# A graph network's edge kernel: group bases turned on TensorE and P split in the first steps, in a rearranged prologue

## The chip, the cores and the metric

The kernel runs on one core of a Trainium2 chip. The metric is the device time of one execution in microseconds. The engines are named as in the profile: PE (TensorE), DVE (VectorE), ACT (ScalarE), POOL (GpSimd), SP (SyncE, which here only issues DMAs).

## What is computed

3125 nodes with 128 features, 103125 edges sorted by their target node `dst`. `radial` is a smearing of the edge's distance over 50 Gaussians.

```python
radial = exp(coeff * (distances[:, None] - offsets[None, :])**2)         # 50 columns
h = silu(concat([x[src], x[dst], radial]) @ Wm1 + bm1)                   # per edge
h = silu(h @ Wm2 + bm2)
out = segment_sum(h @ Wm3 + bm3, dst, 3125)                              # per node
u = silu(concat([x, out]) @ Wu1 + bu1) @ Wu2 + bu2
u = silu(u @ Wi1 + bi1) @ Wi2 + bi2
result = layernorm(x + u)
```

## The kernel before

**Tiling.** Edges are taken in G = 101 groups of 1024, each cut into two halves of 512, so there are H = 202 steps `h`. As `dst` is sorted, the targets of a group lie in a window of 64 nodes, which begins at the group's base. The prologue computes P = x @ Wm1[0:128] and Q = x @ Wm1[128:256] for all nodes and stores both to DRAM (`p_rows`, `q_rows`). In the loop POOL gathers rows of P by `src`, 128 at a time (L547, four gathers for a step, two in one step of eight in 19 of the rounds of eight steps, where PE makes two of the four tiles itself from one-hot matrices, `sum_hot` L721 and `src_hot` L1259). PE turns the rows (L704), adds Q rows of the window and the Gaussians through one product with `left` and `feat` (L709), applies the second layer (L730) and sums over the window (L744). ACT does squares, exponentials and tanh, DVE the rest. The first four steps gather rows of `x` and not of P, so that POOL can begin at once; PE turns those in the prologue (`turn_rows` L661) and multiplies them by `w1a` in the steps.

**Slots.** Gathered rows go to eight slots, one for a step each. Step h of DVE copies the indices of half h+8 (`take_index`, L1182) right behind its first product, and that is what POOL waits for before it gathers half h+8 (`index_ready`).

**The prologue, engine by engine.** P and Q are made in NCH = 7 chunks of 512 columns (the last of 128).
- PE turns x chunk c+1 (L603), multiplies chunk c by `w1a` (L612), and behind chunk 2 adds up the groups' `wide` flags (L627). Then it turns the `src` table (L587), makes Q, turns the `dst` table behind Q chunk 3, turns two weights (L641), the first two sets of rows, computes seven `update_x` products (L658) with `fold_weights` behind the third, and turns the other two sets of rows.
- DVE casts `dst` to `dst_f`, finds each group's least and greatest target (L1094 to L1102), copies P chunks 0 and 1 from PSUM (L1107), makes the bases (L1114 to L1117), copies chunk 2, makes `rel` (L1119), copies chunks 3 to 6, then small constants, the copies of the `dst` table (L1145), `center_wi2`, four `center_x` (L1173 to L1177), `take_folded`.
- ACT copies turned x chunks (L890), with the cast of `src` to `src_f` behind chunk 2 (L894), Q chunks (L903), rounds P to `p_high` in seven pieces (L910), makes squares and exponentials of steps 0 and 1 (L923, L929), which need the `near` loads, copies two sets of turned rows (L1005), adds `bu1` to the seven `update_x` products (L915), copies the other two sets.
- SP issues the loads, then the P stores with the base row's way through DRAM between them, the first `near` loads, `b2_rhs`, the Q stores, `src_rows`, and the first two loads of `left` from `q_rows`, which need the bases and the Q stores.
- POOL gathers the 16 tiles from `x`, waits for all seven P stores, and gathers from `p_rows` to the end.

The order on each engine is that of the code. Where a group's base is to be used as an address, SP and DVE read it from `base_sb`, one row on partition 0; the bases themselves stand in one column, a group to a partition. Before, the column went to DRAM (`base_row`) and came back as a row:

```python
                if c == 1:
                    sp.wait_ge(base_done, 1)
                    sp.dma_start(base_row.rearrange("a g -> g a"), base_i[0:G, :]).then_inc(base_stored, 16)
                    sp.wait_ge(rel_done, 1)
                    sp.dma_start(rel_rows, dst_f[0:GROWS, :]).then_inc(rel_stored, 16)
                if c == 3:
                    sp.wait_ge(base_stored, 16)
                    sp.dma_start(base_sb[:, :], base_row).then_inc(base_loaded, 16)
```

Of the kernel before, what the change touches and what calls it, by code (L numbers as in the profile page):

```python
# [61 lines left out]
def gnn_kernel(nc, x, src, dst, dist, Wm1, bm1, Wm2, bm2, Wm3, bm3, Wu1, bu1, Wu2, bu2, Wi1, bi1,  # L62
# [25 lines left out]
    with ExitStack() as ctx:  # L88
# [10 lines left out]
        base_row = nc.dram_tensor("base_row", (1, G), I32).ap()  # L99
# [63 lines left out]
        base_i = sb("base_i", [P, 1], I32)  # L163
# [72 lines left out]
        base_stored = sem("base_stored")  # L236
        base_loaded = sem("base_loaded")
# [155 lines left out]
        def _(sp):  # L393
# [5 lines left out]
                         x[XB * P:(NB - 1) * P, :].rearrange("(b p) d -> p b d", p=P)).then_inc(x_loaded[2], 16)  # L399
            sp.wait_ge(pads_set, 3)  # L400
            sp.dma_start(xn[0:LASTN, NB - 1, :], x[(NB - 1) * P:N, :]).then_inc(x_loaded[2], 16)
# [30 lines left out]
            for c in range(NCH):  # L432
                store_rows(c, p_done, p_out, p_rows, p_stored)
                if c == 1:
                    sp.wait_ge(base_done, 1)
                    sp.dma_start(base_row.rearrange("a g -> g a"), base_i[0:G, :]).then_inc(base_stored, 16)
                    sp.wait_ge(rel_done, 1)
                    sp.dma_start(rel_rows, dst_f[0:GROWS, :]).then_inc(rel_stored, 16)
                if c == 3:
                    sp.wait_ge(base_stored, 16)  # L440
                    sp.dma_start(base_sb[:, :], base_row).then_inc(base_loaded, 16)
# [4 lines left out]
            for g in range(2):  # L446
                load_rel(g, g)
            sp.wait_ge(b2_loaded, 17)
# [3 lines left out]
            for c in range(NCH):  # L452
                store_rows(c, q_done, q_out, q_rows, q_stored)
            sp.wait_ge(src_done, 1)
            sp.dma_start(src_rows, src_f[0:GROWS, :]).then_inc(src_stored, 16)
            sp.wait_ge(base_loaded, 16)
# [125 lines left out]
        def _(pe):  # L582
# [35 lines left out]
            for c in range(NCH):  # L618
# [4 lines left out]
                if c == 2:  # L623

                    pe.wait_ge(pool_const, 7)
                    pe.wait_ge(wide_done, 1)
                    nc.tensor.matmul(bank[4][:, 0:1], ones_f[0:G, :], wide[0:G, 0:1], start=True, stop=True).then_inc(wide_ps, 1)  # L627
            pe.wait_ge(src_done, 1)
            turn_table(src_f, src_ps, src_col_done)
            pe.wait_ge(w1b_loaded, 16)  # L630
            pe.wait_ge(base_done, 1)
            for c in range(NCH):
                times_x(c, w1b, bank[4:6], q_ps, q_done)
                if c == 3:
                    pe.wait_ge(src_col_done, 2)
                    pe.wait_ge(rel_done, 1)
                    turn_table(dst_f, tables_ps, tables_done)
# [241 lines left out]
        def _(act):  # L879
            act.dma_start(index[:, 0:4, :].rearrange("p s t -> p (s t)"),  # L880
                          src[0:4 * HALF].rearrange("(c p) -> p c", p=P), allow_slow_non_contiguous=True).then_inc(first_index, 16)
            act.wait_ge(pads_set, 1)
# [4 lines left out]
            for c in range(NCH):  # L887
# [3 lines left out]
                if c == 2:  # L891
# [14 lines left out]

            act.wait_ge(p_done, NCH)
            for c in range(NCH):
                bs = chunk_blocks[c]
                nc.scalar.activation(p_high[:, bs.start:bs.stop, :], p_out[:, bs.start:bs.stop, :], ACT.Copy).then_inc(high_done, 1)  # L910
# [51 lines left out]
            def step(h, r, g2_next, k, n=None):  # L962
# [21 lines left out]
                if k == HOT_HALF and n is None and (loops(h) or h < SLOTS):  # L984

                    if loops(h):
# [3 lines left out]
                        .then_inc(src_b_loaded, 16)  # L990
                if n is not None and k == 0:
# [7 lines left out]
            act.wait_ge(lane_done, 2)  # L999
            for h in (0, 1):  # L1000
                squares(h, 0, h)
                gaussians(h, h)
# [7 lines left out]
            for c in range(NCH):  # L1010
                add_bu1(c)
            for h in range(2, 4):
# [56 lines left out]
        def _(dve):  # L1069
# [7 lines left out]

            nc.vector.memset(dst_i[:, REST:GROUP], FAR).then_inc(pads_set, 1)
            nc.vector.memset(src_i[:, REST:GROUP], 0).then_inc(pads_set, 1)
            nc.vector.memset(left[32:WIN, :, :], 0.0).then_inc(zeros_set, 1)  # L1080
            nc.vector.memset(xn[:, NB - 1, :], 0.0).then_inc(pads_set, 1)
# [8 lines left out]

            dve.wait_ge(dst_loaded, 32)
            dve.wait_ge(spare_rows_set, 1)
            link(nc.vector.tensor_copy(dst_f[0:G, :], dst_i[0:G, :]))
            nc.vector.tensor_reduce(least[0:G, 0:1], dst_f[0:G, 0:REST], AX.X, ALU.min)  # L1094
            nc.vector.tensor_reduce(least[0:FULL, 1:2], dst_f[0:FULL, REST:GROUP], AX.X, ALU.min)
            nc.vector.tensor_reduce(most[0:G, 0:1], dst_f[0:G, 0:REST], AX.X, ALU.max)
# [7 lines left out]
            def copy_p(c):  # L1104
                bs = chunk_blocks[c]
                dve.wait_ge(p_ps, c + 1)
                nc.vector.tensor_copy(p_out[:, bs.start:bs.stop, :],  # L1107
                                      bank[2 + c % 2][:, 0:len(bs) * D].rearrange("p (b d) -> p b d", d=D)).then_inc(p_done, 1)

            for c in range(2):  # L1110
                copy_p(c)

# [3 lines left out]
            link(nc.vector.tensor_tensor(base[0:G, 1:2], base[0:G, 0:1], base[0:G, 2:3], ALU.mult))  # L1116
            nc.vector.tensor_copy(base_i[0:G, :], base[0:G, 1:2]).then_inc(base_done, 1)  # L1117
            copy_p(2)
            nc.vector.tensor_scalar(dst_f[0:G, :], dst_f[0:G, :], base[0:G, 1:2], None, ALU.subtract).then_inc(rel_done, 1)  # L1119
            for c in range(3, NCH):  # L1120
                copy_p(c)

            dve.wait_ge(src_col_done, 2)
# [18 lines left out]
            nc.vector.tensor_copy(b2_part[:, 2, :], b2_left[:, 1, :]).then_inc(b2_loaded, 1)  # L1142
            dve.wait_ge(tables_ps, 1)
# [3 lines left out]
            dve.wait_ge(weights_loaded, 16 * 16)  # L1147
# [16 lines left out]

            def center_wi2():
                link(nc.vector.tensor_reduce(wi2_mean[:, :], wi2[:, :], AX.X, ALU.add))
# [285 lines left out]
```

## Time and profile before

| | us |
|---|---|
| median of 3 runs (lowest, highest) | 1012.68 (1011.88, 1013.32) |
| the profiled execution | 1013.98 |
| its span, first to last instruction | 1011.9 |

| engine | busy us | share of the span |
|---|---|---|
| PE | 936.5 | 93% |
| DVE | 711.6 | 70% |
| ACT | 527.5 | 52% |
| POOL | 739.8 | 73% |

The mean granted clock of PE over the span is 0.967 of full speed. A busy share is a mean over the prologue, the loop and the tail, which have different limits. What a change to the prologue is worth depends on which engine's work runs without a break from there to the end, so the stretches and the timelines are to be read before the shares.

### The profile page before, as it was taken

Reading aid. Unit: us, or ns where it says so; the run is one execution under the profiler, and the core shown is the slowest. Engines: PE = TensorE matmul, PEld = TensorE weight load, DVE = VectorE, ACT = ScalarE, POOL = GpSimd, SP = SyncE. Lnnn points to the kernel's source line nnn. Section 1 sums busy time; section 2 is a strip of 40 time slices with the busy share of each in tenths; the row PEclk is TensorE's granted clock in tenths of the full one; section 3 lists DMA queues with packets and bytes.
Section 4 is the critical chain, followed back from the end, with each engine's and each line's share of the span. In section 5 each row is a group of like instructions: output and inputs, shape, how many; then the busy total and the mean of one; then the engine's idle time right before and its main releaser. Section 6 shows DMA issues by size and latency. Waiting matters only on the chain.

```text
span 1011.9 us, 22235 instructions
## 1 busy us (share of the span) xinstructions
PE 936.5 (93%) x6132; PEld 712.2 (70%) x6132; DVE 711.6 (70%) x1738; ACT 527.5 (52%) x882; POOL 739.8 (73%) x784
## 2 busy tenths in 40 slices
PE   6599999999999999999999999999999888888885
PEld 5467777877777787687687777677677555666563
DVE  5668877787787787678678677678677555555555
ACT  2565555555555555455555455455455554655554
POOL 6477777777777777777777777777777777777772
PEclk8799999999999999999999999999999999989996
DMA  9744444344444434434434434443443333434322
GB/s 201 191 118 114 113 119 107 102 115 116 118 112 116 110 99 116 116 94 116 116 94 116 116 101 111 114 109 104 113 111 104 103 102 102 109 95 110 92 71 65
DMA packets 67544, 112.59 MB, mean 111 GB/s; under 512 B 20241, under 2 KB 43298, under 8 KB 67526
## 3 DMA queue, kind: packets, MB, share of 16 engines
q1 hardware_dynamic: 37894, 58.95, 21.1%
q0 software_dynamic: 24576, 50.38, 20.3%
q10 hardware_dynamic: 5056, 3.04, 1.5%
q8 instruction: 8, 0.13, 0.1%
q14 instruction: 10, 0.08, 0.0%
HBM read 106.51 MB, written 5.79 MB: 111 GB/s over the span
## 4 chain that ended last, share of the span: by engine, by line
PE 38%; POOL 38%; issue 14%; DMA 4%; DVE 2%; ACT 1%; POOLq 1%; DVEq 0%; SPq 0%; ACTq 0%
POOL rows L547 38%; PE bank L730 9%; PE bank L709 8%; PE bank L744 7%; PE bank L721 6%; PE bank L704 4%; PE bank L727 3%; DMA rows<-p_rows,index 1%; DMA base_row<-base_i 1%; DMA feat<-in_dst_dram 1%; PE bank L773 1%; DMA near<-rel_rows 1%; PE bank L658 1%; DVE src_hot L1259 0%; PE bank L691 0%
## 5 line engine op out<-in xcount | busy, mean ns | idle before, releaser
L547 POOL DMA_INDIRECT rows<-p_rows,index x752 | 717.4, 954 | 241.2 <-issue 217.7
L970 ACT ACTIVATE th<-bank 128x512 f32<-128x512 f32 x202 | 120.5, 596 | 388.2 <-PE bank L709 388.2
L1279 DVE SCALAR_TENSOR_TENSOR h<-th,bank 128x512 f32<-128x512 f32 x202 | 138.3, 685 | 164.7 <-ACT th L970 162.6
L730 PE MATMUL bank<-w2half,h 128*128 128x128 f32 x1612 | 238.0, 291 | 0.0
L730 PEld LDWEIGHTS bank<-w2half,h 128*128 128x128 f32 x1612 | 199.4, 194 | 47.6 <-issue 47.4
L709 PE MATMUL bank<-feat,left 128*128 128x512 f32 x404 | 213.9, 612 | 0.0
L744 PE MATMUL bank<-hot,h 128*128 128x64 f32 x1612 | 208.5, 272 | 0.0
L744 PEld LDWEIGHTS bank<-hot,h 128*128 128x128 f32 x1612 | 197.1, 193 | 0.1
L1295 DVE SCALAR_TENSOR_TENSOR h<-th,bank 128x512 f32<-128x512 f32 x202 | 137.5, 681 | 69.4 <-ACT th L980 62.2
L1259 DVE TENSOR_SCALAR src_hot<-src_b,node 128x256 fp32r<-128x256 f32 x500 | 157.6, 379 | 0.0
L704 PE MATMUL bank<-ident,rows 128*128 128x128 f32 x752 | 118.7, 279 | 41.6 <-DMA rows<-p_rows,index 41.5
L980 ACT ACTIVATE th<-bank 128x512 f32<-128x512 f32 x202 | 120.4, 596 | 53.6 <-PE bank L730 51.7
L923 ACT ACTIVATE feat<-near,offset 128x512 f32<-128x512 f32 x202 | 144.0, 713 | 5.7 <-DMA near<-rel_rows 5.7
L929 ACT ACTIVATE feat<-feat,rate 128x512 f32<-128x512 f32 x202 | 144.1, 713 | 0.1
L721 PE MATMUL bank<-src_hot,p_high 128*128 128x256 f32 x495 | 130.7, 300 | 0.2 <-DVE src_hot L1259 0.2
L727 PEld LDWEIGHTS bank<-b_rhs,ones_bf 3*128 3x128 bf16 x202 | 18.4, 91 | 155.3 <-issue 153.1
L721 PE MATMUL bank<-src_hot,p_low 128*128 128x256 f32 x495 | 122.6, 282 | 0.0
L704 PEld LDWEIGHTS bank<-ident,rows 128*128 128x128 f32 x752 | 84.4, 143 | 50.1 <-issue 42.5
L1194 DVE TENSOR_REDUCE hot_count<-hot 128x64 f32<-128x512 f32 x101 | 104.4, 1033 | 0.0
L721 PEld LDWEIGHTS bank<-src_hot,p_low 128*128 128x128 f32 x495 | 94.8, 191 | 0.0
L721 PEld LDWEIGHTS bank<-src_hot,p_high 128*128 128x128 f32 x495 | 94.2, 190 | 0.3 <-issue 0.3
L727 PE MATMUL bank<-b_rhs,ones_bf 3*128 3x512 bf16 x202 | 79.6, 394 | 0.0
(152 smaller groups left out, 569.3 us busy)
## 6 DMA issues: line engine op xcount, KB each, us to landing
near<-rel_rows SPq DMA_DIRECT2D x101, 256.0 KB
near<-in_edge_weight_dram SPq DMA_DIRECT2D x100, 200.0 KB
rows<-p_rows,index POOLq DMA_INDIRECT x752
left<-q_rows SPq DMA_DIRECT2D x101, 32.0 KB
src_b<-src_rows ACTq DMA_DIRECT2D x20, 128.0 KB
p_rows<-p_out SPq DMA_DIRECT2D x6, 256.0 KB, 4.1
q_rows<-q_out SPq DMA_DIRECT2D x6, 256.0 KB, 4.1
out_dram<-p_out SPq DMA_DIRECT2D x5, 256.0 KB, 2.3
```

The lines of the kernel that those rows point to most:

```text
L547: nc.gpsimd.indirect_dma_start(rows[:, s, j, :], None, table, bass.IndirectOffsetOnAxis(ap=index[:, s, j:j + 1], axis=0)).then_inc(gathere ...
L704: nc.tensor.matmul(ps[:, j * TILE:(j + 1) * TILE], rows[:, k, j, :], ident[:, :], is_transpose=True, start=j == 0 and not hot_tile(h, k, c ...
L709: nc.tensor.matmul(ps[:, 0:n], left[:, s, :], feat[:, s, at:at + n], start=False, stop=True, skip_group_check=True).then_inc(pre_done, 1)
L721: mm = nc.tensor.matmul(bank[7][:, HALF - HOT_COLS:HALF], table[:, part * PART + b, :], src_hot[:, part % 2, b, :], start=part == 0 and b ...
L727: nc.tensor.matmul(l2_ps[k][:, 0:tiles * D], ones_bf[0:3, :], b2_rhs[:, 0:tiles, :].rearrange("p t d -> p (t d)"), start=True, stop=True)
L730: mm = nc.tensor.matmul(l2_ps[k][:, j * D:(j + 1) * D], h1[:, k, j * TILE:(j + 1) * TILE], w2half[:, :], start=False, stop=True, skip_grou ...
L744: return nc.tensor.matmul(agg_ps[s][:, 0:WIN], h2_tile, hot[:, s, t, :], start=t == 0, stop=True, skip_group_check=True)
L923: nc.scalar.activation(feat[:, s, at:at + HALF], near[:, s, at:at + HALF], ACT.Square, bias=offset[:, :]).then_inc(square_done, 1)
L929: nc.scalar.activation(feat[:, s, at:at + HALF], feat[:, s, at:at + HALF], ACT.Exp, scale=rate[:, :])\
L1259: m = nc.vector.tensor_scalar(src_hot[:, part % 2, b, :], src_b[:, :], node[:, part * PART + b:part * PART + b + 1], None, ALU.is_equal)
L1279: nc.vector.scalar_tensor_tensor(out=h1[:, k % 2, 0:size], in0=th1[:, k % 2, 0:size], scalar=1.0, in1=pre_bank(h, k, n)[:, 0:size], op0=AL ...
L1295: nc.vector.scalar_tensor_tensor(out=h2[:, (k - 1) % 2, 0:size], in0=th2[:, (k - 1) % 2, 0:size], scalar=1.0, in1=l2_ps[(k - 1) % 2][:, 0: ...
```

## The change

- `base_row`, `base_i`, the store, the load and their semaphores are gone. PE turns the column of bases into a row of PSUM by a product with the identity (bank 5, between the P and the Q products); DVE copies it to `base_sb` behind the last P copy; PE waits for that copy before Q chunk 1.
- DVE copies P chunks 0 and 1 between the reduces instead of behind them. The first `center_x` stands ahead of the copies of the `dst` table.
- ACT casts `src` behind x chunk 5 instead of chunk 2, and does the squares and exponentials of steps 0 and 1 behind `add_bu1`. The rounding of P to `p_high` moves from the prologue into steps 0 to 4, in five pieces, and DVE's `split_p`, which takes the rest, into steps 1 to 5.
- SP stores `rel_rows` behind all P stores, and the Q stores ahead of `b2_rhs`.
- DVE clears the last x block first; SP's load into it waits for that alone (it stands at the same place), and ACT's load of `dst` waits for two clears instead of one.

```diff
@@ SP @@
             for c in range(NCH):
                 store_rows(c, p_done, p_out, p_rows, p_stored)
-                if c == 1:
-                    sp.wait_ge(base_done, 1)
-                    sp.dma_start(base_row.rearrange("a g -> g a"), base_i[0:G, :]).then_inc(base_stored, 16)
-                    sp.wait_ge(rel_done, 1)
-                    sp.dma_start(rel_rows, dst_f[0:GROWS, :]).then_inc(rel_stored, 16)
-                if c == 3:
-                    sp.wait_ge(base_stored, 16)
-                    sp.dma_start(base_sb[:, :], base_row).then_inc(base_loaded, 16)
+            sp.wait_ge(rel_done, 1)
+            sp.dma_start(rel_rows, dst_f[0:GROWS, :]).then_inc(rel_stored, 16)
...
             for g in range(2):
                 load_rel(g, g)
+            for c in range(NCH):
+                store_rows(c, q_done, q_out, q_rows, q_stored)
             sp.wait_ge(b2_loaded, 17)
...
-            for c in range(NCH):
-                store_rows(c, q_done, q_out, q_rows, q_stored)
             sp.wait_ge(src_done, 1)
             sp.dma_start(src_rows, src_f[0:GROWS, :]).then_inc(src_stored, 16)
-            sp.wait_ge(base_loaded, 16)
+            sp.wait_ge(base_turned, 1)
@@ PE @@
+            pe.wait_ge(base_done, 1)
+            nc.tensor.matmul(bank[5][0:1, 0:G], base[0:G, 1:2], ident[0:G, 0:G], start=True, stop=True)\
+                .then_inc(base_ps, 1)
             pe.wait_ge(src_done, 1)
             turn_table(src_f, src_ps, src_col_done)
             pe.wait_ge(w1b_loaded, 16)
-            pe.wait_ge(base_done, 1)
             for c in range(NCH):
+                if c == 1:
+                    pe.wait_ge(base_turned, 1)
@@ ACT @@
-            act.wait_ge(pads_set, 1)
+            act.wait_ge(pads_set, 2)
             act.dma_start(dst_i[0:FULL, :], dst_whole).then_inc(dst_loaded, 16)
...
-                if c == 2:
+                if c == NCH - 2:
                     act.wait_ge(edges_loaded, 32)
...
-            act.wait_ge(p_done, NCH)
-            for c in range(NCH):
-                bs = chunk_blocks[c]
-                nc.scalar.activation(p_high[:, bs.start:bs.stop, :], p_out[:, bs.start:bs.stop, :], ACT.Copy).then_inc(high_done, 1)
...
+                if not loops(h) and h < HOT_PARTS:
+                    bs = slice(h * PART, h * PART + PART)
+                    if h == 0:
+                        act.wait_ge(p_done, NCH)
+                    nc.scalar.activation(p_high[:, bs, :], p_out[:, bs, :], ACT.Copy).then_inc(high_done, 1)
...
-            act.wait_ge(lane_done, 2)
-            for h in (0, 1):
-                squares(h, 0, h)
-                gaussians(h, h)
             def copy_turned(h):
...
             for c in range(NCH):
                 add_bu1(c)
+            act.wait_ge(lane_done, 2)
+            for h in (0, 1):
+                squares(h, 0, h)
+                gaussians(h, h)
             for h in range(2, 4):
                 copy_turned(h)
@@ DVE @@
             link(nc.vector.tensor_copy(dst_f[0:G, :], dst_i[0:G, :]))
+            copy_p(0)
             nc.vector.tensor_reduce(least[0:G, 0:1], dst_f[0:G, 0:REST], AX.X, ALU.min)
             nc.vector.tensor_reduce(least[0:FULL, 1:2], dst_f[0:FULL, REST:GROUP], AX.X, ALU.min)
+            copy_p(1)
...
-            for c in range(2):
-                copy_p(c)
...
-            link(nc.vector.tensor_tensor(base[0:G, 1:2], base[0:G, 0:1], base[0:G, 2:3], ALU.mult))
-            nc.vector.tensor_copy(base_i[0:G, :], base[0:G, 1:2]).then_inc(base_done, 1)
+            nc.vector.tensor_tensor(base[0:G, 1:2], base[0:G, 0:1], base[0:G, 2:3], ALU.mult).then_inc(base_done, 1)
             copy_p(2)
+            dve.wait_ge(base_done, 1)
...
             for c in range(3, NCH):
                 copy_p(c)
 
+            dve.wait_ge(base_ps, 1)
+            nc.vector.tensor_copy(base_sb[:, :], bank[5][0:1, 0:G]).then_inc(base_turned, 1)
...
+            dve.wait_ge(weights_loaded, 16 * 16)
+            dve.wait_ge(xt_ps_done, NCH)
+            center_x(0, NB // 4)
             dve.wait_ge(tables_ps, 1)
...
-                dve.wait_ge(high_done, NCH)
+                dve.wait_ge(high_done, part + 1)
...
+                if not loops(h) and 1 <= h <= HOT_PARTS:
+                    split_p(h - 1)
                 if k >= SLOTS - HOT_PARTS and n is None and (loops(h) or h < SLOTS):
                     hot_src(h, r, k - (SLOTS - HOT_PARTS))
-                if not loops(h) and h < HOT_PARTS:
-                    split_p(h)
...
-            for n in range(4):
+            for n in range(1, 4):
                 center_x(NB * n // 4, NB * (n + 1) // 4)
```

## Rows read from the trace of the kernel before

**Rows 1.** Page: the last chain's shares by engine; the costliest group of instructions.
```profile
PE 38%; POOL 38%; issue 14%; DMA 4%; DVE 2%; ACT 1%; POOLq 1%; DVEq 0%; SPq 0%; ACTq 0%
...
L547 POOL DMA_INDIRECT rows<-p_rows,index x752 | 717.4, 954 | 241.2 <-issue 217.7
```

**Rows 2.** Stretches: length, busy us (count) by engine, granted clock, DMA share, GB/s.
```profile
360.00:400.00 40.00, 40.00 (x275) 30.99 (x275) 31.27 (x78) 21.19 (x36) 30.23 (x33) 1.00 0.44 117
400.00:440.00 40.00, 37.85 (x252) 28.91 (x251) 27.59 (x71) 19.70 (x33) 30.23 (x33) 0.96 0.41 106
```

**Rows 3.** Timeline of POOL: start, length, what, count, idle before and its releaser.
```profile
25.51 0.94 POOL L547 DMA_INDIRECT rows<-in_x_dram,index  x1 [0.30 <-issue]
38.60 0.95 POOL L547 DMA_INDIRECT rows<-p_rows,index  x1 [12.15 <-DMA p_rows<-p_out]
...
42.85 1.63 POOL L547 DMA_INDIRECT rows<-p_rows,index  x1 [0.30 <-issue]
...
59.80 0.94 POOL L547 DMA_INDIRECT rows<-p_rows,index  x1 [0.30 <-issue]
...
67.83 0.94 POOL L547 DMA_INDIRECT rows<-p_rows,index  x1 [0.30 <-issue]
...
984.05 0.95 POOL L547 DMA_INDIRECT rows<-p_rows,index  x1 [0.31 <-issue]
```

**Rows 4.** Timeline of DVE: the index copies for halves 8 and 10.
```profile
58.06 0.17 DVE L1182 TENSOR_SCALAR index<-src_col 128x4 int32<-128x4 int32 x1
...
63.38 0.29 DVE L1182 TENSOR_SCALAR index<-src_col 128x4 int32<-128x4 int32 x1
```

**Rows 5.** Timeline of SP's issues (start, length of the issue).
```profile
17.02 1.00 SPq L429 DMA_DIRECT2D p_rows<-p_out  x2
19.40 0.24 SPq L436 DMA_DIRECT2D base_row<-base_i  x1
...
21.79 1.60 SPq L429 DMA_DIRECT2D p_rows<-p_out  x2
...
32.80 1.66 SPq L429 DMA_DIRECT2D p_rows<-p_out  x3
...
38.84 5.28 SPq L429 DMA_DIRECT2D q_rows<-q_out  x7
...
48.49 1.29 SPq L459 DMA_DIRECT2D left<-q_rows  x2
```

**Rows 6.** Waits of SP in the first 62 us: us in total, times, longest.
```profile
SPq L441 <- DMA base_row<-base_i: 9.1, 1, 9.1
```

**Rows 7.** DMA issues from 21 to 23.6 us: KB each, median us to landing.
```profile
p_rows<-p_out SPq DMA_DIRECT2D x2, 256.0 KB, 11.6
```

**Rows 8.** Timeline of PE in the prologue.
```profile
14.66 0.63 PE L603 MATMUL bank<-ident,xn 128*128 128x128 f32 x4 [2.26 <-DMA xn<-in_x_dram]
16.47 2.04 PE L612 MATMUL bank<-w1a,xt 128*128 128x128 f32 x8 [1.18 <-DVE p_out L1107]
...
32.90 1.88 PE L658 MATMUL bank<-xt,wu1a 128*128 128x512 f32 x4
```

**Rows 9.** Timelines of DVE, then of ACT, in the prologue.
```profile
15.64 1.28 DVE L1107 COPY p_out<-bank 128x512 f32<-128x512 f32 x2
...
24.54 0.89 DVE L1107 COPY p_out<-bank 128x512 f32<-128x512 f32 x2 [0.31 <-PE bank L612]
...
33.40 0.95 DVE L1173 TENSOR_TENSOR xn<-xn,bi_all 128x768 f32<-128x768 f32 x1
...
17.57 1.06 ACT L894 ACTIVATE src_f<-feat 101x1024 f32<-101x1024 int32 x1 [6.24 <-DMA feat<-in_src_dram]
...
32.37 3.42 ACT L910 ACTIVATE p_high<-p_out 128x512 fp32r<-128x512 f32 x7
41.49 0.72 ACT L923 ACTIVATE feat<-near,offset 128x512 f32<-128x512 f32 x1 [5.70 <-DMA near<-rel_rows]
...
53.59 1.08 ACT L1005 ACTIVATE xg<-bank 128x512 f32<-128x512 f32 x2
```

## What the change is predicted to do

> **What bounds the kernel now.** I read the chain that ended last first. It names PE and POOL with 38% each [rows 1], so neither is the bound all through. The 40 us stretches separate the two: POOL's busy time is about 30.2 us in every stretch, before and after 400 us, while PE fills its stretches up to 400 us and from there on falls short of them (37.85 of 40) [rows 2]. An engine whose share never changes is waiting for nobody. The timeline of POOL confirms it: after the pause that ends at 38.60 us there are 752 gathers, the last of which starts at 984.05 us; (984.05 - 38.60) / 751 = 1.259 us from start to start, against 0.95 us for the gather and 0.30 us of issue behind it [rows 1, 3]. A few of these intervals at the beginning are longer; the gather at 42.85 us took 1.63 us [rows 3]. So the end of the kernel is **38.60 us + 751 x 1.259 us + one gather + a tail of 27 us** (984.05 + 0.95 = 985.0, span 1011.9). PE is quicker per round than POOL, works off a store of rows gathered ahead, has used it up at 400 us and then waits for POOL. A microsecond saved on PE inside the loop is worth nothing; one by which POOL's stream starts sooner is worth one.
>
> **What could hold the stream back.** Gather slots come free by DVE's L1182 (`take_index` of step h frees half h+8). For h = 8 it ends at 58.06 + 0.17 = 58.23 us and the gather that needs it starts at 59.80 us behind 0.30 us of issue: 1.27 us to spare. For h = 10 it ends at 63.67 us against a gather at 67.83 us: 3.86 us [rows 3, 4]. From there the lead grows, since PE is quicker than POOL up to 400 us [rows 2]. So the start of the loop may lag the gain of POOL by 1.27 us, not more.
>
> **Why POOL starts at 38.60 us.** It waits for all seven P stores. SP issues two of them at 17.02 us, `base_row` at 19.40 us, two more at 21.79 us, and then stands at L441 until `base_row` has landed, 9.1 us of waiting [rows 5, 6]; the last three P stores are issued from 32.80 to 34.46 us, and POOL goes 4.14 us after that. What was queued behind `base_row` was slow as well: the two P stores at 21.79 us took 11.6 us to land [rows 7].
>
> **The change, part by part.**
> 1. *`base_row`, its store, its load and the wait at L441 go.* In their place stand one matmul with 101 columns on PE, between the P and the Q products, one DVE copy of a single row (near 0.2 us, like the small copies around it) and a wait of PE before Q chunk 1. Queued behind that wait is all of Q, and ACT's `q_out` copies wait for that. It costs nothing as long as the copy, which stands right behind the last P copy, ends before PE has done Q chunk 0; by the times below it ends some 0.3 us ahead. Without that cover it costs Q 0.2 to 0.5 us, not POOL.
> 2. *P chunks 0 and 1 are copied earlier.* PE finishes turning x chunk 3 at 14.66 + 0.63 = 15.29 us and then idles 1.18 us, until DVE's copy at 15.64 us [rows 8, 9]. With the copy in front of the reduces PE goes on at 15.29 us. The reduces end 2 x 0.61 us later (with 0.2 us for the later `dst_i` load, `wide_done` is at 17.1 us), just when PE asks for it (15.29 us and up to 2.04 us for the products, 17.1 to 17.3 us [rows 8]). So the PE stream, and each P copy from chunk 2 on, is 1.2 us earlier; the last ends at 24.2 us instead of 25.43 us [rows 9]. PE is at the lower clock here, and an unbroken run may raise the clock a little sooner: up to 0.5 us more.
> 3. *The `src_f` cast moves behind chunk 5.* Its 1.06 us [rows 9] then stand between ACT's copies of x chunks 5 and 6. PE needs chunk 6 only for the last product, so I take zero; if that cover fails it is at most 1.06 us.
> 4. *SP.* Nothing now stands between P stores but the copies. Chunks 4, 5 and 6 are issued at about 23.0, 24.0 and 24.6 us, the last ends at 25.1 us (three took 1.66 us [rows 5]). With 4.14 us to land POOL starts at **29.2 us**, 9.4 us sooner. Bounds: POOL's x gathers end at 26.5 us [rows 3], so it cannot start before 26.75 us (11.85 us sooner); if landing takes 2 us longer among the loads of that time, it is 7.4 us.
> 5. *`rel_rows` goes behind the P stores*, the two distance loads with it. Without `base_row` ahead of it I give it some 5 us, so SP waits until about 30 us and `near` is there by 36 us (before, its four loads were issued right behind the P stores at 34.46 us and ACT got its data at 41.49 us [rows 5, 9]).
> 6. *The way to the loop.* Before, ACT waits for `near` until 41.49 us with PE's `update_x` products behind it. Now `add_bu1` stands ahead of the squares. The first `center_x` (3.06 us, 33.40 to 36.46 us [rows 9]) is put ahead of the table copies and, the small constants being done at about 27.4 us, pushes them back by some 0.5 us, to 31.5 us. PE then turns weights and rows to 32.6 us; `update_x` costs 1.88 us for two chunks at full clock [rows 8], with the fold 7 us; `add_bu1` ends at 39.3 us; squares and gaussians 2.75 us; the copies of turned rows 1.1 us. The loop starts at 43.1 us instead of 54.7 us (the copies from 53.59 us end there [rows 9]). The Q stores begin at 31 us, take 5.28 us to issue and are awaited 4.3 us later as before (48.49 against 44.12 us [rows 5]); with `b2_rhs` and `src_rows` now behind them SP reads `left` at 40.3 us, so it is there at 43 to 44.5 us. The loop starts 10.5 to 11.6 us sooner. DVE still has three `center_x` to do and ends at about 44.9 us, before the first tanh at 45.3 us.
> 7. *P split in the first steps.* 3.42 us of ACT [rows 9] leave the prologue, where ACT was waiting for `near` anyway, and come back as five pieces of about 0.7 us in steps 0 to 4. Each stands behind the step's tanh, so the index of h = 8 is not delayed; later ones by at most 3.5 us in sum, against a lead of 3.86 us and more plus the 1 to 2 us that the loop gains over POOL.
>
> **Sum.** min(9.4, 11 + 1.27) = 9.4 us: POOL's own start decides. The profiled execution took 1013.98 us (span 1011.9 us); it becomes 1004.6 us. The median of the three runs is 1012.68 us, so I predict **1003.3 us**.
>
> **Rivals.**
> - *A, the loop's start binds.* If `near`, `left` or the weights come so late that the loop starts only 5 us sooner, POOL waits at h = 8 and the gain is 5 + 1.27 = 6.3 us: 1006.4 us. For it: a whole series of waits on one queue. Against it: a reserve of some 2.5 us. 9%.
> - *B, the slow landing was not `base_row`'s doing.* The stores at 21.79 us took 11.6 us; if the last store at 24.6 us does so too, POOL starts at 36.2 us and the gain is 2.4 us: 1010.3 us. Against it: those before and after it land in about 4 us. 5%. Beside this, the Trainium skill (DMA: Bandwidth & Descriptors, "Why a DMA increments its semaphore by 16 and not by 1") has a DMA use the largest number of engines up to 16 that divides its slowest dimension, which for the 101 rows of `base_i` is one engine; the trace's 11.6 us agree, no row names the engine.
> - *C, gathers slow down beside DVE.* In the prologue one gather took 1.63 us while `center_x` ran, others beside the same work 0.95 us. If all 11 between 29 and 43 us took 1.63 us, that is 7.5 us, and the gain falls to 2 us: 1010.7 us; with 3 to 6 of them 1006 to 1008 us. 5%. The Trainium skill (GPSIMD Engine Reference, "8. Key points") says that GpSimd shares its SBUF interfaces with VectorE and contends with DVE instructions that have two SBUF inputs; by the trace that is true of at most some.
> - *D, slower.* The stream's pace itself worsens, by other DMA and DVE work falling beside each gather. It decides from 9.4 / 751 = 12.5 ns per gather (1.0% of 1.259 us), and from 15.2 ns the kernel is more than 2 us slower: 1015 us. Against it: the share of 30.2 us is the same in stretches with quite different neighbours [rows 2]. 3%.
>
> **How the numbers follow.** The forecast has 78%, with 1002.0 to 1004.8 us as its own range (0.5 us clock, 1 us landing). The range reaches down to 1001.2 us (POOL right behind its x gathers) and up to 1007.0 us, which takes in A and the mild half of C. A change of 0.2% (2.0 us) is about what a measurement of this kernel can tell from none. Faster: the forecast, A, most of C and half of B, 0.92; same 0.05; slower 0.03.
>
> **What would show it.** POOL's first gather of `p_rows` at 28.7 to 30.2 us and the last at about 974.6 us, with a pace of 1.259 us; no wait of SP between P stores; PE idle before its first product of x chunk 3 gone; first `th` on ACT near 45 us; PE waiting for rows from before 400 us on. It is wrong if POOL shows idle time for DVE's index at h = 8 to 12 (A), if P stores take over 6 us to land (B), or if gathers over 1.4 us crowd before 45 us (C).

## Result, and the profile after

| | before | after |
|---|---|---|
| median of 4 runs, us | 1012.28 | 1001.55 |
| lowest, highest | 1011.4, 1013.32 | 1000.0, 1001.79 |
| profiled execution, its span | 1013.98, 1011.9 | 1001.47, 999.3 |

The ratio is 0.989, with a 95% interval of 0.9873 to 0.9908: 9.3 to 12.9 us less, by the medians 10.7 us. The forecast was 9.4 us less, which is the small end of this interval, and the profiled pair differs by 12.5 us. The median of 1001.55 us lies within the outer range of 1001.2 to 1007.0 us, but below the forecast's own range of 1002.0 to 1004.8 us. So the sign and the mechanism stand, and 1 to 3 us have to be explained.

POOL first. The timeline of POOL after the change (start, length, idle before and its releaser), to be laid beside [rows 3]:

```profile
25.17 0.94 POOL L540 DMA_INDIRECT rows<-in_x_dram,index  x1 [0.30 <-issue]
28.34 0.94 POOL L540 DMA_INDIRECT rows<-p_rows,index  x1 [2.22 <-DMA p_rows<-p_out]
29.58 1.64 POOL L540 DMA_INDIRECT rows<-p_rows,index  x1 [0.30 <-issue]
...
36.52 1.49 POOL L540 DMA_INDIRECT rows<-p_rows,index  x1 [0.30 <-issue]
...
39.57 1.63 POOL L540 DMA_INDIRECT rows<-p_rows,index  x1 [0.30 <-issue]
...
50.23 0.94 POOL L540 DMA_INDIRECT rows<-p_rows,index  x1 [0.30 <-issue]
...
971.37 0.95 POOL L540 DMA_INDIRECT rows<-p_rows,index  x1 [0.30 <-issue]
```

Its pause is 2.22 us instead of 12.15 us. The first gather of `p_rows` is 10.26 us sooner (28.34 against 38.60), the seventeenth, which needs the index of half 8, 9.57 us (50.23 against 59.80), the last 12.68 us (971.37 against 984.05). Between the first and the last lie 943.03 us, that is 1.2557 us a gather against 1.2589 us.

SP, to be laid beside [rows 5]: seven P stores without a wait for anything but the copies, then the rest.

```profile
17.00 7.62 SPq L428 DMA_DIRECT2D p_rows<-p_out  x7
24.66 1.17 SPq L434 DMA_DIRECT2D rel_rows<-dst_f  x1
...
28.79 1.19 SPq L422 DMA_DIRECT2D near<-rel_rows  x2
30.03 7.24 SPq L428 DMA_DIRECT2D q_rows<-q_out  x7
...
42.64 1.28 SPq L452 DMA_DIRECT2D left<-q_rows  x2
```

The last P store is issued by 24.62 us, and POOL goes 3.72 us later. The way to the loop on PE and ACT, then DVE's index for half 8, to be laid beside [rows 4, 8, 9]:

```profile
15.03 1.09 PE L596 MATMUL bank<-ident,xn 128*128 128x128 f32 x4 [3.76 <-DMA xn<-in_x_dram]
15.91 1.92 PE L605 MATMUL bank<-w1a,xt 128*128 128x128 f32 x8
...
36.22 3.18 PE L655 MATMUL bank<-xt,wu1a 128*128 128x512 f32 x8
39.23 1.04 PE L664 MATMUL bank<-ident,rows 128*128 128x128 f32 x8
43.91 1.95 PE L688 MATMUL bank<-xg,w1a 128*128 128x512 f32 x2 [3.64 <-ACT xg L998]
45.65 1.91 PE L706 MATMUL bank<-feat,left 128*128 128x512 f32 x2
...
40.04 0.72 ACT L915 ACTIVATE feat<-near,offset 128x512 f32<-128x512 f32 x1
...
47.60 0.60 ACT L962 ACTIVATE th<-bank 128x512 f32<-128x512 f32 x1 [3.74 <-PE bank L706]
...
48.91 0.17 DVE L1182 TENSOR_SCALAR index<-src_col 128x4 int32<-128x4 int32 x1
```

`near` is there when ACT comes for it at 40.04 us, PE's long pause in `update_x` is gone, and its first product of x chunk 3 follows the turning at once. But PE idles 3.64 us ahead of step 0, and its first two pairs of products there take 1.95 and 1.91 us; at the upper clock the same pairs took 1.12 and 1.10 us (`e6_warm` below). The stretches show it (length, busy us of PE, granted clock, DMA share, GB/s):

```profile
39.00:43.00 4.00, 1.27 (x11) 1.00 0.58 178
43.00:46.00 3.00, 2.09 (x3) 0.68 0.37 94
46.00:50.00 4.00, 4.00 (x11) 0.81 0.58 163
```

The index of half 8 ends at 49.08 us, and the gather that needs it starts at 50.23 us, 1.15 us later; before it was 1.57 us. Not all of that is to spare. In each of the four profiled runs below in which POOL does wait for this index (`e1_again`, `e3_turn_only`, `e5_no_center`, `e11_split`) the gather starts 0.79 us behind the end of the copy. So the reserve is 0.36 us, and it was 0.78 us before, where the prediction counted 1.27 us.

### The profile page after: what moved, and what is told of

It reads as the page before. It is cut to its first block, busy times and chain, and to the rows that moved or that the text cites. A ratio compares the mean times of both kernels' runs of the same rounds, so it can differ in the third digit from the quotient of the medians.

```text
span 999.3 us, 22236 instructions
## 1 busy us (share of the span) xinstructions
PE 933.7 (93%) x6134; PEld 710.8 (71%) x6134; DVE 711.2 (71%) x1738; ACT 526.6 (53%) x880; POOL 737.3 (74%) x784
## 4 chain that ended last, share of the span: by engine, by line
PE 52%; POOL 28%; issue 11%; DMA 4%; DVE 2%; ACT 1%; DVEq 0%; POOLq 0%; SPq 0%; ACTq 0%
POOL rows L540 28%; PE bank L727 12%; PE bank L706 10%; PE bank L741 9%; PE bank L718 8%; PE bank L701 5%; PE bank L724 4%; DMA rows<-p_rows,index 3%; DMA xn<-in_x_dram 1%; PE bank L770 1%; PE bank L605 1%; PE bank L655 0%; PE bank L688 0%; DVE src_hot L1259 0%; PE bank L791 0%
```

## Experiments

Each kernel is the changed one with the edit shown, `e3_turn_only` the one before. Where a few microseconds decide I read the kernel's timeline of POOL as well as its time, as the run-to-run spread of the time is 1 to 3 us. Run beside the first four of these, the kernel before had a median of 1013.21 us.

### The changed kernel again

> The changed kernel once more, unaltered. Theory: its time follows POOL's stream, so the first gather of p_rows falls at 28.3 us (within 0.5 us), the seventeenth at 50.2 us, and the time is 1001 to 1002 us. The gap between the changed kernel's pace (1.2557 us from gather to gather) and the one before (1.2589 us) is either chance from run to run, then this run may show anything from 1.255 to 1.260 us, or it belongs to the program, then it shows 1.2557 us again.

Median 1003.0 us (1001.6 to 1004.5), ratio 0.9895 (0.9873 to 0.9916). The median is above the 1001 to 1002 us expected. POOL starts at 28.16 us, as expected. The seventeenth gather is at 49.86 us, near the 50.2 us expected, but for another reason: only two gathers ahead of it are slow here (1.50 us each), so POOL comes sooner and has to wait for the index. DVE's copy for half 8, then the gather that needs it and the last gather:

```profile
48.81 0.26 DVE L1182 TENSOR_SCALAR index<-src_col 128x4 int32<-128x4 int32 x1
...
49.86 0.95 POOL L540 DMA_INDIRECT rows<-p_rows,index  x1 [0.78 <-DVE index L1182]
...
974.54 0.95 POOL L540 DMA_INDIRECT rows<-p_rows,index  x1 [0.30 <-issue]
```

POOL idles 0.78 us, 0.48 us beyond its usual issue: in this run of the very same kernel the start of the loop binds.

(974.54 - 28.16) / 751 = 1.2602 us a gather, more than before the change. So the quicker pace of the first profiled run is not the program's. Between the two runs of this one kernel lie 3.36 us over 751 intervals. The wait for the index is 0.48 us of it. About 1.9 us come from the short gathers, whose mean is 0.9462 us here and 0.9438 us there, and about 1.0 us from slow ones, as 39 gathers took 0.98 us or more here and 29 there. Over the profiled runs of all the kernels here, which is not one program, the pace lies between 1.2535 and 1.2602 us, 5.0 us for 751 intervals.

### The bases' way through DRAM put back

```diff
                 store_rows(c, p_done, p_out, p_rows, p_stored)
+                if c == 1:
+                    sp.wait_ge(base_copied, 1)
+                    sp.dma_start(base_row.rearrange("a g -> g a"), base_i[0:G, :]).then_inc(base_stored, 16)
+                if c == 3:
+                    sp.wait_ge(base_stored, 16)
+                    sp.dma_start(base_sb[:, :], base_row).then_inc(base_turned, 16)
```

> The changed kernel with the bases' way through DRAM put back (store behind P chunk 1, wait and load behind chunk 3), and nothing else of the change undone. Theory (SP's wait for the base row decides): the last P store is issued at about 33.5 us, POOL starts at 37.3 to 38 us and the kernel takes 9 to 10 us longer, 1010.5 to 1011.5 us. Rival (the rearranged order of DVE and PE carries a good part of the gain): POOL starts by 34 us and it takes under 6 us more.

1011.62 us, ratio 0.9983 (0.9971 to 0.9996). SP and POOL:

```profile
32.77 1.60 SPq L432 DMA_DIRECT2D p_rows<-p_out  x3
...
37.09 0.95 POOL L550 DMA_INDIRECT rows<-p_rows,index  x1 [10.66 <-DMA p_rows<-p_out]
```

The last P store ends its issue at 34.37 us and POOL starts 8.75 us later than in the changed kernel; all but 1.6 us (0.4 to 2.9) of the gain is gone with this one part. The rest of the change is nearly worthless alone, as it stands behind the same wait.

### Only the bases turned, all else as before

```diff
-                    sp.wait_ge(base_done, 1)
-                    sp.dma_start(base_row.rearrange("a g -> g a"), base_i[0:G, :]).then_inc(base_stored, 16)
...
-                if c == 3:
-                    sp.wait_ge(base_stored, 16)
-                    sp.dma_start(base_sb[:, :], base_row).then_inc(base_loaded, 16)
```

(PE's product, DVE's copy and their waits are added as in the change.)

> The kernel before with the bases turned on PE alone; every other order is that of before. Theory: POOL starts at about 29.9 us, but the loop starts at about 49 us, so that the index for half 8 comes at 52.5 us and POOL waits for it by 1.5 to 2 us; the gain on the kernel before is 6.5 to 7.5 us (1005 to 1006 us). Rival (the loop's start is not a bound): no wait of POOL there, a gain of 8.7 us or more.

1006.35 us, ratio 0.993 (0.991 to 0.995), 6.9 us less than before. POOL starts at 30.43 us. DVE's index copy for half 8, then POOL:

```profile
52.98 0.16 DVE L1183 TENSOR_SCALAR index<-src_col 128x4 int32<-128x4 int32 x1
...
51.13 0.94 POOL L542 DMA_INDIRECT rows<-p_rows,index  x1 [0.30 <-issue]
53.93 1.35 POOL L542 DMA_INDIRECT rows<-p_rows,index  x1 [1.85 <-DVE index L1183]
```

The index of half 8 ends at 53.14 us; POOL idles 1.85 us, 1.55 us beyond its usual issue. The index comes 5.09 us sooner than before (53.14 against 58.23 us), the gather that needs it 5.87 us sooner (53.93 against 59.80 us): the difference is the reserve of 0.78 us. The loop's start binds here, and the rearranged order buys two things: 2.1 us of POOL's start (30.43 against 28.34 us) and the removal of this wait.

### The slow store with nobody waiting for it

```diff
+                if c == 1:
+                    sp.wait_ge(base_copied, 1)
+                    sp.dma_start(base_row.rearrange("a g -> g a"), base_i[0:G, :]).then_inc(base_stored, 16)
```

(awaited only at the end of the kernel; the bases are turned on PE.)

> The changed kernel with the column of bases also stored to DRAM behind P chunk 1, element by element as before, and nobody waiting for it until the end. It takes the store's backlog apart from SP's wait. Theory (what is queued behind that store lands late): P stores land only when it does, POOL starts at 32 to 34 us, the kernel takes 4 to 5.5 us longer, 1005.5 to 1007 us. Rival (only SP's wait did harm): POOL starts at 28.3 to 28.8 us and the time is that of the changed kernel.

1009.83 us, ratio 0.9973 (0.996 to 0.9987). SP's issues, POOL's first gather, and the landing of the last P store:

```profile
19.40 9.84 SPq L432 DMA_DIRECT2D p_rows<-p_out  x5
29.29 2.97 SPq L441 DMA_DIRECT2D rel_rows<-dst_f  x1
```
```profile
36.91 0.94 POOL L548 DMA_INDIRECT rows<-p_rows,index  x1 [10.36 <-DMA p_rows<-p_out]
```
```profile
p_rows<-p_out SPq DMA_DIRECT2D x1, 64.0 KB, 11.7
```

POOL starts at 36.91 us, as late as with the wait (37.09 us). I had expected 32 to 34 us. So SP's wait, which the profile of before shows with 9.1 us [rows 6], is hardly a cost of its own: the five P stores queued behind the store of 404 bytes land 5.8 to 11.7 us after their issue, the later the longer, against 2.9 to 4.3 us for all seven in `e1_again`, and the issues themselves grow longer (9.84 us for five). By the medians this kernel is 1.8 us quicker than the one with the wait, but the intervals of the two overlap. From this, taking only the wait away, and leaving the store in its place, would have gained little; that was not tried on the kernel before.

### The same store over 112 rows

```diff
-                    sp.dma_start(base_row.rearrange("a g -> g a"), base_i[0:G, :]).then_inc(base_stored, 16)
+                    sp.dma_start(base_row.rearrange("a g -> g a"), base_i[0:GROWS, :]).then_inc(base_stored, 16)
```

> e4_store_only with a column of 112 instead of 101 elements stored, still 4 bytes each and nobody waiting. Theory (a DMA over 101 rows, a prime number, goes to a single DMA engine, whose queue then holds up its share of everything behind; 112 rows are spread over sixteen, as the Trainium skill has it in DMA: Bandwidth & Descriptors, on the number of engines): the P stores land in about 4 us, POOL starts at 28.3 to 29.5 us, the time is that of the changed kernel, 1001 to 1003 us. Rival (4-byte writes to DRAM are slow however they are spread): POOL starts at 34 us or later, as with 101.

1007.22 us, ratio 0.9944 (0.9923 to 0.9965), POOL's start at 33.33 us. That is between the two: 3.6 us sooner than with 101 rows, 5.0 us later than without the store. The number of rows matters, but it isn't all of the cost. By the rule of the Trainium skill (DMA: Bandwidth & Descriptors, "Why a DMA increments its semaphore by 16 and not by 1"), the largest divisor up to 16, 101 rows go to one DMA engine and 112 rows to sixteen; POOL's start moves in the direction that this would give, and no row here names the engines. Why 112 rows still cost 5.0 us is open: SP's issue of the last P store alone took 5.41 us, and this is one profiled run (the intervals of the two ratios just touch). ACT also stood between two Q copies for something that the trace calls remote, but the last P copy had ended before that, at 22.71 us, so this did not hold up the P stores.

```profile
27.83 1.08 ACT L908 ACTIVATE q_out<-bank 128x512 f32<-128x512 f32 x2 [3.00 <-remote]
```

### POOL's start made late alone

```diff
             pool.wait_ge(p_stored, 16 * NCH)
+            pool.wait_ge(rel_loaded[1], 16)
```

> The changed kernel, in which POOL waits ahead of its first gather of p_rows for the second load of near from rel_rows too (issued by 30 us). Nothing else is later. Theory (the end follows POOL's start one to one): POOL starts at 33 to 35 us, its 17th gather and its last one move by the same amount, the kernel takes as much longer, 4.5 to 6.5 us, 1006.5 to 1008.5 us. Rival (PE's rows gathered ahead take up a late start): under 3 us longer, or a smaller shift at the last gather than at the first.

1008.6 us, ratio 0.9957 (0.9944 to 0.997).

```profile
34.51 1.35 POOL L540 DMA_INDIRECT rows<-p_rows,index  x1 [8.35 <-DMA near<-rel_rows]
...
978.53 0.95 POOL L540 DMA_INDIRECT rows<-p_rows,index  x1 [0.30 <-issue]
```

The start is 6.2 to 6.4 us later than in the two runs of the changed kernel, the last gather 4.0 to 7.2 us, the spread of the pace being in it; the median is 5.6 to 7.1 us more. So the rows that POOL has gathered ahead take up nothing that these runs can tell.

### P rounded in the prologue

```diff
+            act.wait_ge(p_done, NCH)
+            for part in range(HOT_PARTS):
+                bs = slice(part * PART, part * PART + PART)
+                nc.scalar.activation(p_high[:, bs, :], p_out[:, bs, :], ACT.Copy).then_inc(high_done, 1)
             def add_bu1(c):
```

(and the five pieces in the steps are gone.)

> The changed kernel with the rounding of P put back into the prologue, ahead of the copies of turned rows (five pieces, 3.4 us of ACT). Theory: ACT is on the way to the loop now, the index for half 8 comes 2 to 2.6 us later, at 51.3 us, and POOL waits for it for 1.2 to 2 us beyond its usual 0.3 us; the kernel takes 1.2 to 2 us longer by POOL's timeline. Rival (the piece was free in the prologue, as it was before): nothing moves.

1003.01 us, ratio 0.9904 (0.9887 to 0.992). The expected wait isn't there: the index of half 8 ends at 48.76 us, sooner than in the changed kernel. The reason is in what came before. In this run Q was done at 29.39 us instead of 31.31 us, since PE was at the upper clock sooner (granted clock 1.00 from 14 to 20 us, 0.50 in the changed kernel). From the last Q copy to the squares it is 10.33 us (29.39 to 39.72) against 8.73 us (31.31 to 40.04): the pieces cost 1.6 us of the way to the loop, and luck with the clock paid for them. Of the 3.24 us that they take, half was cover that the prologue still had. The time doesn't tell the two apart.

### center_x left out

The kernel leaves the centring of x and its bias out; its time is read without that part.

```diff
-            center_x(0, NB // 4)
...
-            for n in range(1, 4):
-                center_x(NB * n // 4, NB * (n + 1) // 4)
```

> The changed kernel with all four center_x left out, so x is neither given its bias nor centred before it is added. Theory (a gather that starts while DVE runs an operation with two SBUF inputs stands still until that operation ends): none of the gathers ahead of the loop takes over 1.1 us, against three of 1.49 to 1.64 us, and the sixteenth starts 20 x no more than 0.1 us off 15 x 1.25 = 18.8 us behind the first, 1.9 us sooner than in the changed kernel. The index of half 8 then binds: POOL waits about 1 us there, and the kernel gains 1 to 1.5 us by POOL's timeline. Rival (the slow gathers are the DMA's): still two or three over 1.4 us.

POOL in the 16 us from 27 to 43 us, without `center_x` and then in the changed kernel (busy, mean ns):

```profile
L540 POOL DMA_INDIRECT rows<-p_rows,index x12 | 11.3, 944 | 4.8 <-issue 3.4 <-DMA p_rows<-p_out 1.4
```
```profile
L540 POOL DMA_INDIRECT rows<-p_rows,index x11 | 12.3, 1119 | 5.3 <-issue 3.0 <-DMA p_rows<-p_out 2.2
```

None of these gathers takes over 0.95 us. The sixteenth starts 18.73 us behind the first, against 20.65 us. The gain is lost at once, as the index then binds:

```profile
46.76 0.94 POOL L540 DMA_INDIRECT rows<-p_rows,index  x1 [0.30 <-issue]
49.23 0.94 POOL L540 DMA_INDIRECT rows<-p_rows,index  x1 [1.52 <-DVE index L1181]
```

Time 1001.68 us, ratio 0.9886 (0.987 to 0.9903): not told apart from the changed kernel.

### PE kept busy ahead of step 0

```diff
             for h in range(2, 4):
                 turn_rows(h)
+            pe.wait_ge(p_done, NCH)
+            for n in range(4):
+                nc.tensor.matmul(bank[2 + n % 2][:, :], w1a[:, :], xt[:, 0:HALF], start=True, stop=True)
```

> The changed kernel with four more products of 512 columns on PE, of no use, in its 3.6 us of idle time ahead of step 0 (they write banks 2 and 3). Theory (the loop's start is not the bound by about 0.9 us, but close to it): PE stays at the upper clock, the index of half 8 comes 1.5 to 1.8 us sooner, POOL's 17th gather is where it was (50.2 us, or 49.9 us) and the time does not move beyond chance. Rival (the loop's start counts): the time falls by 1.5 us or more.

```profile
43.00:46.00 3.00, 1.93 (x5) 1.00 0.35 93
...
43.69 1.12 PE L691 MATMUL bank<-xg,w1a 128*128 128x512 f32 x2 [0.20 <-ACT xg L1001]
45.69 1.10 PE L709 MATMUL bank<-feat,left 128*128 128x512 f32 x2 [0.88 <-DMA left<-q_rows]
```

The clock stays up and the first product takes 1.12 us, but PE then waits 0.88 us for `left`. The index of half 8 ends at 48.46 us, 0.6 us sooner, not 1.5 to 1.8. POOL's seventeenth gather is at 50.02 us, as before, and the time 1002.44 us, ratio 0.9897 (0.9881 to 0.9914), is not told apart from the changed kernel's. Beside the first profiled run of the changed kernel, where the start of the loop didn't bind by 0.36 us, a sooner loop buys nothing; in its repeat, where it bound, 0.48 us were to be had, too little for the time to show.

### center_x in small pieces, with and without the busy PE

```diff
-                link(nc.vector.tensor_tensor(xb, xb, bi2_all[:, :].rearrange("p (a d) -> p a d", a=1)
-                                             .broadcast_to([P, b1 - b0, D]), ALU.add))
+                for a, b in parts:
+                    m = nc.vector.tensor_tensor(xn[:, a:b, :], xn[:, a:b, :],
+                                                bi2_all[:, :].rearrange("p (a d) -> p a d", a=1).broadcast_to([P, b - a, D]), ALU.add)
+                link(m)
```

(two blocks a piece, the subtraction likewise.)

> e6 with center_x's additions and subtractions cut into pieces of 256 columns, nothing left out. Theory (a gather that starts within a two-input operation waits for the end of that operation alone): no gather ahead of the loop takes over 1.3 us, POOL's 17th gather comes at 48.5 to 49 us instead of 50.2 us, and since the index comes early too the kernel gains 1 to 1.7 us on the changed one. Rival (the gather waits for the whole row of operations, or for DMA): gathers of 1.5 us and more as before, no gain.

> The changed kernel with center_x's additions and subtractions in pieces of 256 columns, without the added products on PE. Theory (a gather that starts within a two-input operation stands until it ends): the 17th gather is 20.2 to 20.8 us behind the first (21.7 to 21.9 us in the changed kernel), unless the index of half 8 binds, which at about 49.1 us is just in time for a first gather at 28.3 us; then POOL waits about 0.5 us there. The time is 0.5 to 1.5 us less, within what such runs can hardly tell.

No gather of `p_rows` ahead of the loop takes over 1.11 us in either. With the busy PE I had expected the seventeenth at 48.5 to 49 us; it is at 50.57 us, 20.50 us behind the first (21.89 us in the changed kernel), but POOL happened to start at 30.07 us, as the last P copy came at 24.99 us in that run; 1001.87 us, ratio 0.9889 (0.9873 to 0.9906). Without it, 20.88 us from a start at 29.18 us with 0.5 us of waiting for the index; 1002.53 us, ratio 0.9895 (0.9871 to 0.9918). The collision is gone, 1.0 to 1.4 us by the timeline, and the time can't show it: neither version is told apart from the changed kernel.

## Why the prediction was right or wrong

The step that failed is a term of the sum, POOL's start (part 4), together with the pace that was held constant. The choice between the two terms of the minimum (part 6) was right in one profiled run and wrong in the other.

- *What bounds the kernel: shown.* POOL's stream from its first gather of `p_rows` to its last has no pause but at the index, and a start that is 6.2 us late alone costs 5.6 to 7.1 us. One sign missed: PE was to wait for rows from before 400 us on, but in the changed kernel it still filled the stretch from 400 to 440 us (40.00 of 40 us busy, 37.85 before).
- *Part 1 (base row): right in its sum, with one cause misplaced.* Putting it back costs about 9 us. I took SP's wait and the late landing together; `e4_store_only` shows that the landing alone costs nearly all of it. The new copy of the row on DVE ended at 23.93 us and PE did not wait for it.
- *Part 2 (P copies earlier): undersized.* PE ran without a break from 15.03 us and its granted clock rose in the stretch from 20 us on, before the change from 22 us on. The stretches of the changed kernel (length, busy us of PE, granted clock, DMA share, GB/s):

```profile
18.00:20.00 2.00, 2.00 (x11) 0.50 0.93 258
20.00:22.00 2.00, 2.00 (x19) 0.95 0.90 253
```

  and of the kernel before:

```profile
20.00:22.00 2.00, 2.00 (x11) 0.50 0.30 86
22.00:24.00 2.00, 2.00 (x17) 0.78 1.05 262
```

  The last P copy ended at 23.78 us; the sum had 24.2 us, though the turning of x chunk 3 began 0.4 us later than in it (15.03 against 14.66 us).
- *Part 4 (POOL's start): the term that was mis-sized.* 28.34 us against 29.2 us predicted, 0.4 us of it from part 2 and 0.4 us from the landing, 3.72 us against the 4.14 us that I took from the row of a busier moment. The gain at the start was 10.3 us, not 9.4 us. `e1_again` has the same, 28.16 us, 10.4 us sooner than before; by the medians the two measured 10.7 and 10.2 us.
- *The pace: taken for a constant, and that failed.* I multiplied 751 intervals by one run's 1.259 us and gave the pace room only as rival D, on the slower side. The changed kernel's profiled run had 1.2557 us (2.4 us of the 12.68 us at the last gather), its repeat 1.2602 us, so one program differs by 4.5 ns a gather, 3.4 us in all. The last gather of the repeat, 974.54 us, falls on the predicted 974.6 us by luck: POOL started 1.0 us sooner than predicted and the 751 intervals took 0.9 us longer than before. The range's low end of 1001.2 us had no room for the pace: it was to be POOL's earliest start, though the 11.85 us given for that make 1000.8 us, and one run of the changed kernel (1000.0 us) was below both.
- *Part 6 (the way to the loop): its sum was right to 0.8 us and its meaning wrong.* The loop began at 43.91 us (43.1 us predicted), but the first tanh came at 47.6 us and not at 45 us, because PE had idled 3.64 us and ran step 0 at the lower clock; I had seen `left` coming late, not this. `left` itself was issued at 42.64 us, not at 40.3 us, behind 7.24 us of Q issues instead of 5.28 us; PE didn't wait for it here, but did in `e6_warm`, where the first pair of products was quick and `left` issued at 43.41 us. The index of half 8 came only 9.15 us sooner than before (49.08 against 58.23 us), and the reserve that is added to this was 0.78 us, not 1.27 us. With the measured terms the sum reads min(10.3, 9.15 + 0.78) = 9.9 us: the loop's start would decide. In the first profiled run it did not, by 0.36 us, because three slow gathers kept POOL back; in `e1_again` POOL waited 0.48 us for the index. That the sum's choice held in the first run was luck.
- *Part 5 and part 3: as predicted.* `near` was there before ACT came for it at 40.04 us; the `src_f` cast behind chunk 5 delayed nothing, Q ended at 31.31 us.
- *Part 7 (P in the first steps): right by its mechanism.* Left in the prologue the pieces cost 1.6 us on the way to the loop.
- *Rivals.* A was nearer than its 9% said: its wait is there in `e3_turn_only` with 1.55 us and in `e1_again`, the changed kernel itself, with 0.48 us, though at far less than the price put on it. B was excluded in the changed kernel (3.72 us), and by `e4_store_only` it was `base_row`'s doing. C was real but small: three gathers in the prologue took 0.55 to 0.70 us more, 1.9 us together against some 1.2 us before. The prediction named one slow gather of before (1.63 us at 42.85 us) and overlooked a second, 1.44 us at 39.85 us.

## What to carry to other kernels

Find the engine whose share of busy time is the same in every stretch: the end of the kernel is its start plus its count times its pace, and a prologue is worth what it does to that start. An element-wise store of a few hundred bytes, put into the queue that carries the transfers the start waits for, cost here as much with nobody waiting for it as with a wait; turning the column into a row on PE avoids it. Before a reserve is counted on, measure in a run that does wait how long the waiting engine takes behind its releaser: here it was 0.79 us and not the 0.30 us of issue. When a stream of hundreds of equal operations sets the time, a few nanoseconds of pace between runs are microseconds, so the pace's spread belongs into the range, and changes of 1 to 2 us are judged by the timeline.

## What was not expected of the hardware

- **A gather that starts within a DVE operation with two SBUF inputs stands until that ends.** The rows of DVE in the changed kernel:

```profile
29.45 0.96 DVE L1153 TENSOR_TENSOR xn<-xn,xb_mean 128x768 f32<-128x768 f32 x1
...
35.37 0.96 DVE L1153 TENSOR_TENSOR xn<-xn,xb_mean 128x768 f32<-128x768 f32 x1
36.24 0.95 DVE L1149 TENSOR_TENSOR xn<-xn,bi_all 128x768 f32<-128x768 f32 x1
...
39.30 1.08 DVE L1149 TENSOR_TENSOR xn<-xn,bi_all 128x896 f32<-128x896 f32 x1
```

  The gathers at 29.58, 36.52 and 39.57 us start inside the first, third and fourth of these and take 1.64, 1.49 and 1.63 us: 0.94 us plus what was left of the operation (0.83, 0.67 and 0.81 us) less 0.12 us. The gather at 35.27 us starts 0.1 us ahead of the second and takes 0.94 us. Cut into pieces of 256 columns the operations cost a gather 0.17 us at most, and without them nothing. The Trainium skill (GPSIMD Engine Reference, "8. Key points") names the shared SBUF interface and the two SBUF inputs; these runs agree, and in them only the start of a gather is sensitive. An operation of which one input is in PSUM did nothing: the gather at 48.99 us began inside `hot<-bank,rel_col` and took 0.94 us. Such `TENSOR_TENSOR` operations are not the only ones that hold a gather up. In the kernel before, a gather of `x` began inside a `TENSOR_SCALAR` with 0.31 us left and took 1.13 us:

```profile
19.89 0.74 DVE L1119 TENSOR_SCALAR dst_f<-dst_f,base 101x1024 f32<-101x1024 f32 x1
...
20.32 1.13 POOL L547 DMA_INDIRECT rows<-in_x_dram,index  x1 [0.31 <-issue]
```

- **404 bytes stored by element delayed the P stores queued behind them, and with them POOL's start, by 8.6 us**, and 448 bytes over 112 rows by 5.0 us.
- **The pace of the gathers differs between runs of one kernel**, 1.2557 and 1.2602 us, in part because every short gather is some 2 ns longer in one run than in the other.
